# Attention tiles written out without a loop, with one order of logits and maxima across the tile borders

### What does this kernel compute?

```python
h = _rmsnorm(x, norm_w)
v = (h @ W_v.T).reshape(B, T, H, M)
gate_logits = (h @ W_a.T).reshape(B, T, H, M, M + 1)
gates = jax.nn.softmax(gate_logits, axis=-1)
a0, A = gates[..., 0], gates[..., 1:]
def step(state, inp):
    At, ut = inp                       # ut = a0 * v
    new = jnp.einsum('bhij,bhj->bhi', At, state) + ut
    return (new, new)
# h_out: the states of all steps, in order
return x + h_out @ W_out.T
```

### What was edited?

The loop goes: all 36 iterations are written out, with `it` an integer. A slot's number comes from one function of tile and pair. `slot_free` finds, for each pair, the pair that used the slot before. On TensorE, subtract 6 and turn 7 of a tile, which stood at the tile's end, now stand behind logits 0 of the next tile, and subtract 7 stands behind logits 1 of the next tile (it stood behind logits 0). ScalarE's calls are written in a new form.

```diff
         def iterations(eng, body):
-            for it in range(LAG_A):
-                body(it, it // 2, it % 2, turn_of(it))
-            with eng.Fori(0, (TILES - 2 * LAG_A) // 6) as q:
-                for u in range(LAG_A, LAG_A + 6):
-                    body(6 * q + u, 3 * q + u // 2, u % 2, turn_of(u))
-            for it in range(TILES - LAG_A, TILES + LAG_A):
-                body(it, it // 2, it % 2, turn_of(it))
-        def turn_of(it):
-            return PAIRS_OF_HEADS * it % 3
+            for it in range(TILES + LAG_A):
+                body(it, it // 2, it % 2)
+        def slot(it, j):
+            return (PAIRS_OF_HEADS * it + j) % 3
+        def last_user(j):
+            return (0, j - 3) if j >= 3 else (1, j - 3 + PAIRS_OF_HEADS)
...
             def slot_free(it, j):
-                if not (early(it, 1) and j < 3):
-                    pe.wait_ge(ex_ok, PAIRS_OF_HEADS * it + j - 2)
-                if j == 2 and on(it, LAG_A):
-                    pe.wait_ge(ot_full, it - LAG_A + 1)
-                if j == 4:
-                    pe.wait_ge(v_sb, it + 1)
-                if j == 5 and ahead(it):
-                    pe.wait_ge(ht_full, it + 2)
-                if j == 7 and on(it, LAG_A):
-                    pe.wait_ge(o_sb, it - LAG_A + 1)
+                back, i = last_user(j)
+                if early(it, back):
+                    return
+                pe.wait_ge(ex_ok, PAIRS_OF_HEADS * (it - back) + i + 1)
+                if i == 1:
+                    pe.wait_ge(v_sb, it - back + 1)
+                if i == 2 and ahead(it - back):
+                    pe.wait_ge(ht_full, it - back + 2)
+                if i == 4 and on(it - back, LAG_A):
+                    pe.wait_ge(o_sb, it - back - LAG_A + 1)
+                if i == 7 and on(it - back, LAG_O):
+                    pe.wait_ge(ot_full, it - back - LAG_O + 1)
...
+            def maxima_off(it, j):
+                if j < 2 and on(it, 1):
+                    subtract(it - 1, PAIRS_OF_HEADS - 2 + j, slot(it - 1, PAIRS_OF_HEADS - 2 + j))
+                if j >= 2 and on(it, 0):
+                    subtract(it, j - 2, slot(it, j - 2))
+                if j == 0 and on(it, 1):
+                    turn_maxima(it - 1, PAIRS_OF_HEADS - 1, slot(it - 1, PAIRS_OF_HEADS - 1))
+                if j >= 1 and on(it, 0):
+                    turn_maxima(it, j - 1, slot(it, j - 1))
...
                     if on(it, 0):
                         logits(par, j, r)
-                    if j == 0 and on(it, 1):
-                        subtract(it - 1, PAIRS_OF_HEADS - 1, (rot + 2) % 3)
-                    if on(it, 0):
-                        if j >= 2:
-                            subtract(it, j - 2, (r + 1) % 3)
-                        if j >= 1:
-                            turn_maxima(it, j - 1, (r + 2) % 3)
-                if on(it, 0):
-                    subtract(it, PAIRS_OF_HEADS - 2, (rot + PAIRS_OF_HEADS - 2) % 3)
-                    turn_maxima(it, PAIRS_OF_HEADS - 1, (rot + PAIRS_OF_HEADS - 1) % 3)
+                    maxima_off(it, j)
...
-            def body(it, q, par, rot):
-                if on(it, 1):
-                    exponential(it - 1, 1 - par, PAIRS_OF_HEADS - 1, q - (1 if par == 0 else 0), (rot + 2) % 3)
-                if on(it, LAG_A):
-                    out_columns(it - LAG_A, (rot + 2) % 3)
+            def body(it, q, par):
                 for j in range(PAIRS_OF_HEADS):
-                    r = (rot + j - 2) % 3
...
+                    i = (j - 2) % PAIRS_OF_HEADS
+                    r = slot(it - 1 if j < 2 else it, i)
+                    if j < 2 and on(it, 1):
+                        exponential(it - 1, 1 - par, i, q - (1 if par == 0 else 0), r)
+                    if j == 1 and on(it, LAG_A):
+                        out_columns(it - LAG_A, r)
+                    if j >= 2 and on(it, 0):
+                        exponential(it, par, i, q, r)
+                    if j == 0 and on(it, 1):
+                        copy_maxima(it - 1, PAIRS_OF_HEADS - 1, slot(it - 1, PAIRS_OF_HEADS - 1))
+                    if j >= 1 and on(it, 0):
+                        copy_maxima(it, j - 1, slot(it, j - 1))
...
-                if on(it, 0):
-                    exponential(it, par, PAIRS_OF_HEADS - 2, q, (rot + PAIRS_OF_HEADS - 2) % 3)
-                    copy_maxima(it, PAIRS_OF_HEADS - 1, (rot + PAIRS_OF_HEADS - 1) % 3)
```

More of the change, by code:

```diff
@@ L1185, in _ @@
             pe.wait_ge(spread_ok, 1)
-            h_transpose(0, 0, 2)
+            h_transpose(0, 0, slot(-1, 7))
             def values(par, r):
@@ L1203, in out_product, with body @@
                 last.then_inc(o_ok, 1)
-            def body(it, q, par, rot):
+            def maxima_off(it, j):
[7 more added lines that the diff above has]
+                    turn_maxima(it, j - 1, slot(it, j - 1))
+            def body(it, q, par):
                 for j in range(PAIRS_OF_HEADS):
+                    r = slot(it, j)
                     if on(it, 0):
@@ L1210, in body @@
                         pe.wait_ge(ex_ok, PAIRS_OF_HEADS * TILES)
+                        pe.wait_ge(ot_full, it - LAG_A + 1)
                     elif j == 7 and on(it, LAG_O):
@@ L1214, in body @@
                         pe.wait_ge(ht_lo, it + 1)
-                    r = (rot + j) % 3
                     if j == 1 and on(it, 0):
@@ L1274, in _ @@
                 x_self(k)
-            h_columns(0, 0, 2)
+            h_columns(0, 0, slot(-1, 7))
             def exponential(it, par, j, uses, r):
@@ L1308, in output, with body @@
                 act.activation(halves(out_rows), beside[r], ACT.Copy, scale=1.0 / WS).then_inc(o_sb, 1)
-            def body(it, q, par, rot):
-                if on(it, 1):
-                    exponential(it - 1, 1 - par, PAIRS_OF_HEADS - 1, q - (1 if par == 0 else 0), (rot + 2) % 3)
-                if on(it, LAG_A):
-                    out_columns(it - LAG_A, (rot + 2) % 3)
-                for j in range(PAIRS_OF_HEADS):
-                    r = (rot + j - 2) % 3
-                    if on(it, 0):
[L1318 to L1328, removed]
+            def body(it, q, par):
+                for j in range(PAIRS_OF_HEADS):
+                    i = (j - 2) % PAIRS_OF_HEADS
[10 more added lines that the diff above has]
+                        copy_maxima(it, j - 1, slot(it, j - 1))
+                    if j == 3 and on(it, 0):
+                        values(it, par, r)
+                    if j == 4 and on(it, 0) and ahead(it):
+                        h_columns(it + 1, 1 - par, r)
+                    if j == 5 and (not isinstance(it, int) or it + 2 < TILES):
+                        h_row(it + 2, par)
+                        x_self(it + 2)
@@ L1432, in _, with maximum @@
             dve.engine_nop().then_inc(scales_ok, 1)
-            def maximum(it, h, rot):
+            def maximum(it, par, h):
                 j = h // 2
-                r = (rot + j) % 3
+                r = slot(it, j)
                 if h % 2 == 0:
@@ L1476, in other_work @@
                     if place % 3 == 2 and on(it, 0):
-                        maximum(it, place // 3, rot)
+                        maximum(it, par, place // 3)
                     if place % 3 == 2 and isinstance(it, int) and it >= TILES:
```

### Where does the old version spend its time?

How to read it: one execution, slowest core, us unless ns; L and a number is a source line. 1 busy time by engine, 2 the same in 40 slices (tenths; PEclk the granted TensorE clock), 3 DMA queues, 4 the chain that set the end, 5 groups by cost and what they waited for, 6 DMA issues and landing times. The chain is left out here.

```text
span 2133.0 us, 46957 instructions
## 1 busy us (share of the span) xinstructions
PE 1623.1 (76%) x14384; PEld 1293.6 (61%) x14385; DVE 1462.8 (69%) x4210; ACT 822.2 (39%) x1551; POOL 910.7 (43%) x1290
## 2 busy tenths in 40 slices
PE   0376799999993577777777777777258799999983
PEld 0365689999972344545544544555137699999973
DVE  0658654454568389989989989999956654544565
ACT  0455544444432333333333333333153244444431
POOL 0027622222137466656656656666300722222165
PEclk9998899999995799999999999999658999999997
DMA  9320223222325288787877877878506012122135
GB/s 159 126 80 1 62 72 99 89 97 90 99 85 175 69 212 208 202 205 182 206 200 182 207 195 184 210 192 218 141 11 251 21 60 64 59 66 61 50 91 152
DMA packets 214243, 273.74 MB, mean 128 GB/s; under 512 B 78289, under 2 KB 193745, under 8 KB 209745
## 3 DMA queue, kind: packets, MB, share of 16 engines
q1 hardware_dynamic: 200336, 234.65, 41.4%
q0 software_dynamic: 13760, 37.26, 6.4%
HBM read 149.70 MB, written 122.16 MB: 127 GB/s over the span
## 5 line engine op out<-in xcount | busy, mean ns | idle before, releaser
L444 PE MATMUL psum<-work,expert_weights 128*128 128x256 f16 x5280 | 629.4, 277 | 27.7 <-DVE work L828 25.5
L444 PEld LDWEIGHTS psum<-work,expert_weights 128*128 (+1 forms) x5280 | 523.6, 100 | 100.9 <-DVE work L828 12.7
L1147 PE MATMUL psum<-gate_weights,work 128*128 128x272 f16 (+1 forms) x3840 | 459.7, 274 | 125.1 <-ACT expert_weights L1282 53.0
L1147 PEld LDWEIGHTS psum<-gate_weights,work 128*128 128x128 f16 x3840 | 339.8, 101 | 205.5 <-ACT expert_weights L1282 116.0
L940 POOL DMA_INDIRECT work<-token_rows,tokens_of_slots x156 | 147.6, 946 | 467.4 <-PE psum L370 440.6
L1282 ACT ACTIVATE expert_weights<-psum 128x544 f32<-128x544 f32 x256 | 159.6, 623 | 452.4 <-PE psum L1180 452.4
L459 PE MATMUL psum<-expert_weights,work 128*128 (+1 forms) x2640 | 327.2, 274 | 8.4 <-DVE work L834 8.3
L826 DVE SCALAR_TENSOR_TENSOR work<-work,psum 128x512 f32<-128x512 f32 x220 | 150.9, 686 | 265.4 <-ACT work L625 265.2
L459 PEld LDWEIGHTS psum<-expert_weights,work 128*128 128x128 f16 x2640 | 254.9, 98 | 38.4 <-issue 7.7
L632 ACT ACTIVATE work<-work 128x512 f16<-128x512 f32 x220 | 138.5, 630 | 351.0 <-DVE work L828 351.0
L834 DVE TENSOR_TENSOR work<-work 128x512 f16<-128x512 f32 x220 | 158.4, 720 | 165.7 <-ACT work L632 165.7
(11 more groups left out here) (155 smaller groups left out, 1505.6 us busy)
## 6 DMA issues: line engine op xcount, KB each, us to landing
gates<-expert_weights SPq DMA_DIRECT2D x128, 576.0 KB, 5.0
expert_weights<-gates SPq DMA_DIRECT2D x128, 576.0 KB, 7.6
slot_outputs<-gate_weights SPq DMA_DIRECT2D x78, 256.0 KB, 2.1
expert_weights<-in_w SPq DMA_DIRECT2D x18, 512.0 KB, 10.7
split_weights<-expert_weights SPq DMA_DIRECT2D x18, 512.0 KB, 2.9
expert_weights<-split_weights SPq DMA_DIRECT2D x1, 9216.0 KB, 37.2
token_rows<-gate_weights SPq DMA_DIRECT2D x2, 4096.0 KB, 14.6
expert_weights<-in_W_a SPq DMA_DIRECT2D x17, 256.0 KB, 4.1
```

The lines of the kernel that those rows point to most:

```text
L444: last = pe.matmul(ps[:, h, c * ITEM:(c + 1) * ITEM], g.wf[:, bass.ds(wbase + off, P)], xt[par][:, lx, k], start=(i == 0), stop=(i == 5))
L1147: last = pe.matmul(out, left[:, l, k], right[r][:, k], start=(i == 0), stop=(i == 5))
```

### How long did it take before?

| what | value |
|---|---|
| median of 3 runs | 2135.09 us (2134.23 to 2137.73) |
| profiled execution: its own time, its span | 2135.1 us, 2133.0 us |
| busy over the span: PE, DVE, ACT, POOL | 1623.1 (76%), 1462.8 (69%), 822.2 (39%), 910.7 (43%) us |
| busy in the stretch 810 to 1395 us (585 us): PE, DVE, ACT, POOL | 436.12, 535.86, 211.89, 369.44 us |
| DMA share and granted PE clock there | 0.78, 0.97 |

### Faster or slower?

New time over old: 1.0021, so close to no change.

| | before | after |
|---|---|---|
| median of 20 runs each | 2134.21 us (2130.92 to 2137.73) | 2139.69 us (2132.86 to 2141.24) |
| ratio after to before, 95% interval | | 1.0021 (1.0014 to 1.0028) |
| profiled execution: its own time, its span | 2135.1 us, 2133.0 us | 2135.72 us, 2133.9 us |
| busy in the stretch 810 to 1395 us: PE, DVE, ACT, POOL | 436.12, 535.86, 211.89, 369.44 us | 423.65, 513.41, 204.89, 373.41 us |
| granted PE clock there | 0.97 | 1.00 |

The account below looks back on a forecast made before the run. The prediction took the TensorE-ScalarE chain through three slots to bound attention's tile at 25.1 us. Looped tiles from about 608 to 602 us, plus some 4 for lower clock and 7 at the ends, net +5: 2141 us, range 2112 to 2160.

Parts of the forecast that it names:

- The loop's cost: Three back edges of attention's loop removed and tiles of 23.85 us as in the written-out ones: some 36 us gained over 24 tiles.
- The new order's cost: At tile borders, subtract 7 behind values and logits 1: logits 7 to logits 2 takes 9.3 us (8.04 before), a tile 25.1.
- That VectorE would not set the tile: In attention's tiles, the TensorE-ScalarE chain of 9.3 + 15.8 = 25.1 us sets the tile, not VectorE's scan and maxima.
- The sum: Whole kernel: 24 looped tiles from about 608 to 602 us, plus some 4, written-out tiles lose about 7; net +5 us.
- 4 for a lower clock: In the 24 formerly looped tiles, some 4 us added for stretches at the lower clock.
- The written-out tiles at the two ends: Tiles at both ends of attention, already written out before, lose about 7 us.
- the three cases forecast: Kernel's time against before: faster by over 0.2% (chance 0.28), within 0.2% (0.24), slower (0.48).
- The other side's case: Border order hidden, all tiles keep 23.85 us, time 2099 us; faster by over 0.2% had chance 0.28.

### Why was the prediction right?

The main cause of the outcome: the change joins a gain of 37 us to a loss of 41 to 42 us, which nearly cancel. Writing the tiles out, with the old order of TensorE's work kept, took 2097.55 us, 0.9828 (0.9803 to 0.9852) of the time before. The new order at the tile borders then makes every tile 25.2 us long instead of 23.85, and takes it all back: 2139.69 us, 1.0021 (1.0014 to 1.0028) of before.

*The loop's cost* was forecast as some 36 us and measured as 36.7 (32 to 42, from the ratio's interval). It has two parts. Four copies of the scan's state on VectorE and the first logits behind a back edge, before:

```profile
1030.45 0.36 DVE L1458 COPY work<-psum 128x256 f32<-128x256 f32 x1
...
1054.69 0.36 DVE L1458 COPY work<-psum 128x256 f32<-128x256 f32 x1
...
1107.74 0.36 DVE L1458 COPY work<-psum 128x256 f32<-128x256 f32 x1
...
1261.46 0.36 DVE L1458 COPY work<-psum 128x256 f32<-128x256 f32 x1
...
1262.51 2.90 PE L1147 MATMUL psum<-gate_weights,work 128*128 128x272 f16 x12 [3.93 <-issue]
```

A turn of six tiles took 153.7 us from one copy to the copy six tiles on, but the shortest tiles inside a turn 24.24, so what belongs to a back edge cost 153.7 - 6 x 24.24 = 8.3 us, three times 25 us. At the three edges TensorE stood 3.5 to 4.1 us for the issue of its first logits. Then it ran at the lower of its two levels, 1.2 GHz, for some 6 us (granted clock 0.50 from 1108 to 1114 us, after 4 us in which it was busy for 0.29): these logits took 2.90 us instead of 1.55. The Trainium skill says under "Instruction fetch mechanics" on its page "Runtime: NRT & Kernel Launch" that a taken branch to code outside the fetched window waits for a fetch from memory; the trace agrees in this, that waits of 2.7 to 4.1 us stand at the three back edges on VectorE and TensorE, and that the kernel with all 36 iterations written out shows none of them in attention. That a fetch is what they wait for, no trace here shows. The other part is 24 tiles of 24.24 us that became 23.85, together 9.4 us.

*The new order's cost* was forecast by following the three slots through the border: subtract 7, that of the tile's last pair, moved behind values and logits 1 (2.23 us), lets exponential 7 and the two copies of the scan's output run when TensorE has nothing left to do. The forecast was 9.3 us from logits 7 to logits 2 and a tile of 25.1; the changed kernel has 9.40 and 25.2. With subtract 7 alone late a tile took 24.93 us, with subtract 6 and turn 7 alone late 24.16, with the old order 23.85: four fifths of the cost hang on subtract 7, as argued.

*That VectorE would not set the tile* held for the new order. VectorE had the most busy time of all in the stretch from 810 to 1395 us before (535.86 of 585 us), which invites the thought that freeing it of loop work shortens the time. After the change it was busy 513.41 us and waited 68 us for logits between 780 and 1510 us (30 before): the loop between TensorE and ScalarE, through the three slots, set the tile.

*The sum* came to +5 us; the runs have +4.5 (3.0 to 6.0, the ratio's interval times 2134 us), and the medians are 5.5 apart. That it came so near is in part luck. In the profiled pair the 24 tiles went from 608.8 to 605.0 us. The forecast was 608 to 606: 602 for the tiles and 4 for a lower clock. The 4 us were not needed, the granted clock being 1.00, and the tiles were 0.1 us longer each than forecast, so two misses offset each other in part. The written-out tiles at the two ends lost 6.2 us (forecast 7). Attention as a whole is 2.3 us longer in the profiled pair, half of what the runs have. One profile on each side can't close that gap: the stage ahead of attention, which nothing here touches, ended anywhere from 705.8 to 713.9 us in six profiled executions of six kernels. The two large terms are shown; where the last 2 to 3 us lie stays open. The interval, 0.14 to 0.28%, also leaves open whether the kernel is slower by more than 0.2%, the likeliest of the three cases forecast, or by a little less.

*Added to the looped kernel alone*, the new order cost 21 us (2153.36 us, 1.0100, 1.0080 to 1.0121), half of what it cost the written-out one. In the loop a tile had been 24.24 us, not 23.85, so 24 times 0.39 us, or 9.4, were already lost; and a back edge then cost 157.6 - 6 x 25.37 = 5.4 us instead of 8.3, three times 2.9. Costs on two chains that run side by side don't add.

*The other side's case* was that the border order is hidden and the time 2099 us. It isn't hidden; but 2099 is what the written-out kernel takes without the new order (2097.55).

### What carries over to other kernels?

When a software pipeline is made regular ("the same order everywhere"), look at what the irregular place was hiding: here the border's odd order let ScalarE's three operations run under TensorE's longest work of the tile. Follow the buffer that is reused soonest through the new order, in issue order and with the measured durations; that gave the tile's length to 0.1 us. The busy share did not: VectorE was busy 92% of the stretch from 810 to 1395 us in the loop's kernel and 92% in the one written out with the old order (537.25 of 585 us), whose tile TensorE and ScalarE set. And where a change has two parts, measure each without the other: the net 0.2% hid a kernel 1.7% faster than the one before.

### What did the runs show of the hardware that was not expected?

VectorE's step of the scan, four operations and one maximum, takes 1.46 us in the loop and 1.36 us in written-out tiles of the same kernel. Timeline of DVE before, two consecutive maxima inside the loop, then two in a written-out tile:

```profile
1010.58 0.44 DVE L1439 TENSOR_REDUCE work<-psum 128x16 bf16<-128x272 f32 x1
...
1012.04 0.43 DVE L1439 TENSOR_REDUCE work<-psum 128x16 bf16<-128x272 f32 x1
...
1429.52 0.43 DVE L1439 TENSOR_REDUCE work<-psum 128x16 bf16<-128x272 f32 x1
...
1430.88 0.43 DVE L1439 TENSOR_REDUCE work<-psum 128x16 bf16<-128x272 f32 x1
```

The operations take the same time to within 0.02 us; the gaps between them differ. Sixteen steps make 1.6 us a tile. In the loop's tile of 24.24 us (1030.45 to 1054.69) VectorE waited for logits for 0.4 us in all; in a tile of 23.85 us of the kernel written out with the old order it waited 1.4 us. This fits that VectorE's chain bounds the loop's tile, and TensorE with ScalarE the written-out one. In the loop the waits compare with register values, in the written-out tiles with constants, and the loop's kernel has more instructions in all (46957 to 44078 by the pages of the profile); which of these makes the gaps was not tried.
